# Bias rows as bf16 products of three exact parts, and packing ahead of the key spread, in a graph layer with sliced attention

**Trace summary.** How to read it: one execution, slowest core, us unless ns; L and a number is a source line. 1 busy time by engine, 2 the same in 40 slices (tenths; PEclk the granted TensorE clock), 3 DMA queues, 4 the chain that set the end, 5 groups by cost and what they waited for, 6 DMA issues and landing times.

```text
span 4013.0 us, 52801 instructions
## 1 busy us (share of the span) xinstructions
PE 3354.4 (84%) x13834; PEld 2308.3 (58%) x13834; DVE 3364.6 (84%) x5724; ACT 1851.5 (46%) x5380; POOL 2885.6 (72%) x3066
## 2 busy tenths in 40 slices
PE   3889888788888888878888888878888888888887
PEld 2566654566555665556555565555655566555555
DVE  6899978898888889888898888988888888988653
ACT  3445545454445454554454554544544545443220
POOL 5777777777777777777777777777777777777720
PEclk7999988899888999889998999889988899988997
DMA  7555555566656566566665566656665666655522
GB/s 253 163 178 180 174 181 179 168 192 196 201 182 196 187 205 201 184 191 192 202 205 178 185 194 208 191 188 189 199 213 179 193 190 205 194 176 187 165 82 89
DMA packets 335577, 743.92 MB, mean 185 GB/s; under 512 B 70458, under 2 KB 186813, under 8 KB 317886
## 3 DMA queue, kind: packets, MB, share of 16 engines
q0 software_dynamic: 144672, 395.24, 33.6%
q1 hardware_dynamic: 171550, 307.93, 22.3%
q10 hardware_dynamic: 19072, 37.50, 2.7%
HBM read 656.50 MB, written 83.89 MB: 184 GB/s over the span
## 4 chain that ended last, share of the span: by engine, by line
PE 45%; DVE 21%; DVEq 16%; POOL 6%; issue 6%; ACT 3%; DMA 1%; SPq 1%; ACTq 0%; POOLq 0%
PE bank L1270 22%; DVEq L812 11%; POOL sb_gathered L617 6%; PE bank L1242 4%; PE bank L1338 4%; DVE sb_pick_sel L682 3%; PE bank L1222 3%; DVE sb_top_keys L641 3%; DVE sb_keys L646 3%; PE bank L1339 2%; DVEq L846 1%; DVE sb_cand L646 1%; PE bank L1412 1%; PE bank L1232 1%; DVE sb_head_neg L778 1%
## 5 line engine op out<-in xcount | busy, mean ns | idle before, releaser
L617 POOL DMA_INDIRECT sb_gathered<-normed_table,sb_indices x3014 | 2875.5, 954 | 961.5 <-issue 937.1
L810 DVE TENSOR_REDUCE sb_agg_f<-sb_gathered 128x256 f32<-128x6144 f32 (+1 forms) x128 | 1352.0, 10562 | 0.4 <-issue 0.2
L1270 PE MATMUL bank<-sb_pick_table,sb_pick_sel 128*128 128x256 f32 x5952 | 1307.9, 379 | 4.2 <-DVE sb_pick_sel L682 4.2
L1270 PEld LDWEIGHTS bank<-sb_pick_table,sb_pick_sel 128*128 128x128 f32 x5952 | 1122.3, 190 | 152.2 <-DMA sb_pick_table<-normed_table 4.6
L1099 ACT ACTIVATE sb_h_t<-bank 128x512 f32<-128x512 f32 x128 | 76.4, 597 | 1037.0 <-PE bank L1313 1037.0
L1054 ACT ACTIVATE sb_mask<-sb_adj_t 128x2048 bf16<-128x2048 int32 x128 | 506.0, 3953 | 102.6 <-ACT sb_swt_out L1076 68.9
L682 DVE TENSOR_TENSOR sb_pick_sel<-bank,sb_pick_id 128x2048 f32<-128x2048 f32 (+1 forms) x128 | 417.0, 3258 | 4.0 <-PE bank L1251 2.3
L1318 PE MATMUL bank<-sb_gnn_w,sb_h_t 128*128 128x256 f32 x1024 | 308.9, 454 | 88.1 <-ACT sb_h_t L1099 88.1
L1065 ACT ACTIVATE sb_sw<-bank,sb_head_neg 128x64 f32<-128x64 f32 x1024 | 305.2, 326 | 109.4 <-DVE sb_head_neg L778 108.8
L1242 PE MATMUL bank<-sb_sw,sb_xn 128*128 128x512 f32 x512 | 333.5, 788 | 0.0
L1338 PE MATMUL bank<-sb_wlog,sb_xn_t 128*128 128x512 f32 x512 | 257.5, 625 | 60.6 <-ACT sb_xn_t L1110 60.6
(11 more groups left out here) (209 smaller groups left out, 3957.6 us busy)
## 6 DMA issues: line engine op xcount, KB each, us to landing
sb_adj_t<-in_adj SPq DMA_DIRECT2D x128, 1024.0 KB
sb_gathered<-normed_table,sb_indices POOLq DMA_INDIRECT x3014
turned_weights<-sb_swt_out ACTq DMA_DIRECT2D x128, 256.0 KB, 2.6
sb_sw_cur<-turned_weights SPq DMA_DIRECT2D x112, 256.0 KB, 4.0
sb_x_t<-in_x SPq DMA_DIRECT2D x128, 128.0 KB
sb_xn_t<-normed_table SPq DMA_DIRECT2D x128, 128.0 KB, 3.7
sb_pick_table<-normed_table SPq DMA_DIRECT2D x8, 2048.0 KB, 8.6
x_rows<-sb_x SPq DMA_DIRECT2D x128, 128.0 KB, 1.9
```

Source lines behind the costliest of these rows:

```text
L617: pool.indirect_dma_start(out=gathered[:, s, k * C:(k + 1) * C], out_offset=None, in_=tables[own], in_offset=bass.IndirectOffsetOnAxis(ap= ...
L810: v.tensor_reduce(agg_f[:, :], gathered[:, s, 0:rows * C].rearrange("p (k c) -> p c k", k=rows), AX_X, ALU.max).then_inc(gather_free, 1)
L1270: last = mm(dst[:, C:2 * C], pick_sel[:, j, k * P:(k + 1) * P], pick_table[:, j, :], start=(j == 0), stop=(j == TILES - 1))
```

**Starting point.**

| what | us |
|---|---|
| median of 3 runs | 4024.03 |
| lowest and highest | 4019.97, 4025.64 |
| profiled execution, its own time | 4014.96 |
| its span in the trace | 4013.0 |
| TensorE busy (PE) | 3354.4 (84%) |
| VectorE busy (DVE) | 3364.6 (84%) |
| GpSimd busy (POOL) | 2885.6 (72%) |
| ScalarE busy (ACT) | 1851.5 (46%) |

**Task.**

```python
agg = max over the first 25 neighbours of layernorm(x); max(agg, 0) if a row has <= 25 neighbours
x = x + relu(concat(layernorm(x), agg) @ gnn_W + gnn_b)
xn = layernorm(x)
xm = (xn @ W_x.T + b_x), 8 heads of 64
sw = softmax((xm @ W_slice.T + b_slice) / max(temperature, 1e-6))        # 8 heads x 64 slices
st = (fx.T @ sw) / (sum of sw + 1e-5), fx = xn @ W_fx.T + b_fx
ot = hydra(st)                                                            # a small mixer over 64 slices
x = x + (sw @ ot) @ out_w.T + out_b
```

**Patch.** Both bias rows are kept as three bf16 parts in rows 0, 32 and 64 of `bias16`, each the rest that the parts before it leave; the rows between are multiplied by zero rows of `ones16`. The parts are added by one bf16 product of 65 rows. The parts are made once, on VectorE, from rows broadcast over 65 partitions. Packing for the tile five ahead moves from behind `pick_rows` to ahead of `spread_keys`, and the masks and the adjacency loads run one tile further ahead. At the start the first adjacency tile is loaded first, the loads of tiles 3 and 4 are issued among the weights, and the first normalisation moves from VectorE to ScalarE.

```diff
+        PART_ROWS = 65
+        ones16 = sb("ones16", [P, P], BF16)
+        bias16 = sb("bias16", [P, DI + C], BF16)
...
         def _(sp):
+            sp.dma_start(adj_t[:, :], adj_rows[0:P, :]).then_inc(adj_landed, 16)
             for k in range(TILES // CHUNK):
...
-            sp.dma_start(adj_t[:, :], adj_rows[0:P, :]).then_inc(adj_landed, 16)
...
-                (wg_b, gnn_b),
+                (agg_f[0:PART_ROWS, :], gnn_b[0, :].partition_broadcast(PART_ROWS)),
...
+                if j == 2:
+                    load_adjacency(3)
+                if j == 5:
+                    load_adjacency(4)
                 sp.dma_start(dst, src).then_inc(weights_landed, 16)
-            for m in range(3, 6):
+            for m in (5, 6):
                 load_adjacency(m)
...
-                    if exists(n + 6):
+                    if exists(n + 7):
-                        sp.wait_ge(adj_used, n + 6)
+                        sp.wait_ge(adj_used, n + 7)
...
         def _(v):
...
-            for m in range(TILES):
-                last = v.tensor_scalar(first_x[:, m, :], first_x[:, m, :], first_mv[:, m, 0:1], first_rstd[:, m:m + 1],
-                                       ALU.subtract, ALU.mult)
+            v.scalar_tensor_tensor(out=first_shift, in0=first_mv[:, :, 0], scalar=-1.0, in1=first_rstd,
+                                   op0=ALU.mult, op1=ALU.mult).then_inc(first_shift_ready, 1)
...
-            v.tensor_tensor(blog.rearrange("p (h g) -> p h g", h=H),
-                            bank[5][0:1, :].rearrange("p (h g) -> p h g", h=H),
-                            rtemp[0:1, :].unsqueeze(2).to_broadcast([1, H, G]), ALU.mult)
+            v.tensor_tensor(sw[0:PART_ROWS, :].rearrange("p (h g) -> p h g", h=H),
+                            bank[5][0:PART_ROWS, :].rearrange("p (h g) -> p h g", h=H),
+                            rtemp[0:PART_ROWS, :].unsqueeze(2).to_broadcast([PART_ROWS, H, G]), ALU.mult)
+            v.memset(ones16[:, :], 0.0)
+            v.drain()
+            for row in (0, 32, 64):
+                v.memset(ones16[row:row + 1, :], 1.0)
             v.wait_ge(weights_landed, 16 * N_WEIGHTS)
+            for whole, c0, c1 in ((sw, 0, DI), (agg_f, DI, DI + C)):
+                rest, parts = whole[0:PART_ROWS, :], bias16[0:PART_ROWS, c0:c1]
+                v.tensor_copy(parts, rest)
+                v.drain()
+                v.tensor_tensor(rest, rest, parts, ALU.subtract)
+                v.drain()
+                v.tensor_copy(bias16[32:64, c0:c1], whole[32:64, :])
+                v.tensor_copy(bias16[64:65, c0:c1], whole[64:65, :])
+                v.drain()
+                v.tensor_tensor(whole[64:65, :], whole[64:65, :], bias16[64:65, c0:c1], ALU.subtract)
+                v.drain()
+                v.tensor_copy(bias16[64:65, c0:c1], whole[64:65, :])
...
         def _(act):
...
+            make_mask(0)
+            act.wait_ge(eps_ready, 1)
...
+            for m in range(TILES):
+                last = nc.scalar.activation(first_x[:, m, :], first_x[:, m, :], ACT.Identity, scale=first_rstd[:, m:m + 1],
+                                            bias=first_shift[:, m:m + 1])
...
-            for m in range(5):
+            for m in range(1, 6):
                 make_mask(m)
...
-                    if exists(n + 5):
-                        make_mask(n + 5)
+                    if exists(n + 6):
+                        make_mask(n + 6)
...
         def _(pe):
...
-                    mm(bank[4][:, 0:C], ones[64:65, :], wg_b, start=False, stop=True).then_inc(gnn_psum, 1)
+                    mm(bank[4][:, 0:C], ones16[0:PART_ROWS, :], bias16[0:PART_ROWS, DI:DI + C], start=False, stop=True).then_inc(gnn_psum, 1)
                     two_next = not mixing if s == 0 else next_two(i, mixing)
                     if exists(n + 1):
                         pe.wait_ge(keys_ready, n + 5 if exists(n + 4) else TOTAL)
                         if finish:
                             pe.wait_ge(out_ready, ending[-1][0] + 3)
+                        if exists(n + 5):
+                            pack_bits(n + 5)
                         spread_keys(n + 1, 1 - s, two_next)
...
-                    mm(bank[5][:, :], ones[0:1, :], blog, start=False, stop=True).then_inc(logits_psum, 1)
+                    mm(bank[5][:, :], ones16[0:PART_ROWS, :], bias16[0:PART_ROWS, 0:DI], start=False, stop=True).then_inc(logits_psum, 1)
                     if exists(n + 1):
                         own_rows(n + 1, 1 - s, p + s + 1)
                         pick_rows(n + 1, b + 1 if isinstance(i, int) and i == PAIRS - 1 and s == 1 else b, two_next)
-                    if finish:
-                        pe.wait_ge(out_ready, ending[-1][0] + 3)
-                    if exists(n + 5):
-                        pack_bits(n + 5)
-                    else:
-                        pe.wait_ge(keys_ready, TOTAL)
                     if mixing:
                         mix_steps(b, i, s, 2)
```

More of the change, by code:

```diff
@@ L79, in adj_ffn @@
         eps_col = sb("eps_col", [P, 1])
-        zeros = sb("zeros", [1, C])
+        zeros = sb("zeros", [1, P])
         pack = sb("pack", [P, SEG, P], BF16)
@@ L91, in adj_ffn @@
         bias_rows = sb("bias_rows", [P, CONV])
-        blog, convb = bias_rows[0:1, 0:DI], bias_rows[32:33, :]
-        wg_b = bias_rows[64:65, 0:C]
+        convb = bias_rows[32:33, :]
         bout = sb("bout", [P, C])
+        PART_ROWS = 65
+        ones16 = sb("ones16", [P, P], BF16)
+        bias16 = sb("bias16", [P, DI + C], BF16)
         wfx = sb("wfx", [P, 2, DI])
@@ L98, in adj_ffn @@
         rtemp = sb("rtemp", [P, H])
-        slice_pair = sb("slice_pair", [P, P])
-        b_slice2 = sb("b_slice2", [1, P])
         bx_col = sb("bx_col", [P, 4])
@@ L154, in adj_ffn @@
         swt_out = sb("swt_out", [P, DI])
+        slice_pair, b_slice2 = swt_out[:, 0:P], swt_out[0:1, P:2 * P]
         sw_cur = sb("sw_cur", [P, 2, DI])
@@ L193, in adj_ffn @@
         first_rstd = gathered[:, 1, TILES * 8:TILES * 9]
+        first_shift = gathered[:, 1, TILES * 9:TILES * 10]
         gathered_flat = gathered[:, :, :].rearrange("p s c -> p (s c)")
@@ L225, in adj_ffn @@
         const_step = sem("const_step")
+        eps_ready = sem("eps_ready")
+        first_shift_ready = sem("first_shift_ready")
         dve_consts = sem("dve_consts")
@@ L355, in over_batches_by_table @@
             pairs(eng, B - 2, MIX_PAIRS, pair, True, 0, True)
-            with eng.Fori(0, MIX_PAIRS) as i:
+            with eng.Fori(0, MIX_PAIRS - 1) as i:
                 pair(B - 1, i, 0, True, 1, False)
-            for i in range(MIX_PAIRS, PAIRS):
-                pair(B - 1, i, 0, True, 1, True)
+            for i in range(MIX_PAIRS - 1, PAIRS):
+                pair(B - 1, i, 0, True, 1, i >= MIX_PAIRS)
         def next_two(i, mixing):
@@ L393, in _ @@
                              ).then_inc(first_x_landed[k], 16)
-            sp.dma_start(adj_t[:, :], adj_rows[0:P, :]).then_inc(adj_landed, 16)
             sp.wait_ge(dve_consts, 1)
             for j in range(2):
-                sp.dma_start(tables[j][N:ROWS, :], zeros[:, :]).then_inc(zero_rows_stored, 16)
+                sp.dma_start(tables[j][N:ROWS, :].rearrange("r (k c) -> r k c", c=P),
+                             zeros[:, :].unsqueeze(1).to_broadcast([1, C // P, P])).then_inc(zero_rows_stored, 16)
             sp.dma_start(x_t[:, 0, :], x_rows[0:P, :]).then_inc(x_landed[0], 16)
@@ L421, in _ @@
             chunks = "(m p) c -> p m c"
-            for dst, src in (
+            for j, (dst, src) in enumerate((
                 (wg[:, :, :], gnn_w.rearrange(chunks, p=P)),
-                (wg_b, gnn_b),
+                (agg_f[0:PART_ROWS, :], gnn_b[0, :].partition_broadcast(PART_ROWS)),
                 (wfx[:, :, :], wfx_t.rearrange(chunks, p=P)),
@@ L441, in _ @@
                 (bout[:, :], out_b[0, :].partition_broadcast(P)),
-            ):
+            )):
+                if j == 2:
+                    load_adjacency(3)
+                if j == 5:
+                    load_adjacency(4)
                 sp.dma_start(dst, src).then_inc(weights_landed, 16)
-            for m in range(3, 6):
+            for m in (5, 6):
                 load_adjacency(m)
@@ L518, in pair @@
                         store_normed(i, s, p, prepare, own)
-                    if exists(n + 6):
-                        sp.wait_ge(adj_used, n + 6)
-                        sp.dma_start(adj_t[:, :], adj_rows[bass.ds((n + 6) * P, P), :]).then_inc(adj_landed, 16)
+                    if exists(n + 7):
+                        sp.wait_ge(adj_used, n + 7)
+                        sp.dma_start(adj_t[:, :], adj_rows[bass.ds((n + 7) * P, P), :]).then_inc(adj_landed, 16)
                     if prepare == 1:
@@ L560, in wait_steps @@
                 pool.wait_ge(const_step, steps[0])
+            pool.memset(eps_col[:, :], LN_EPS).then_inc(eps_ready, 1)
             stepped(pool.memset(ident[:, :], 0.0))
@@ L566, in _ @@
```

(27 more changed lines are left out.)

**Effect.** Change in run time: -0.41%.

The changed kernel took 4007.94 us (median of 8 runs, 4002.83 to 4013.28) against 4024.84 us for the kernel before (median of 8, 4018.78 to 4031.32). The ratio is 0.9959, with a 95% interval of 0.995 to 0.9969: faster, but by 17 us where 65 were forecast, and outside the stated range. The two profiled executions stand closer than the medians: 4014.96 and 4007.34 us. So the two traces hold 7.6 of the 17 us; the rest is that the profiled execution before was quicker than any of its timed ones.

What follows compares the result with a forecast made beforehand. TensorE and VectorE taking turns were taken to set the pace. Gains of 63 and 10 (biases), 20 (packing) and 5 us (start) made 98; two thirds, 65, off 4024 gave 3959 us, range 3915 to 3995.

Steps and rivals of the forecast that it cites:

- the premise that TensorE and VectorE take turns: Where the change acts, the two engines were said to alternate, TensorE holding 45% of the chain's span.
- the last factor: Final step of the sum: two thirds of the 98 us kept, 65 us, giving 3959 us.
- the 98 us of removed TensorE work: Sum of gains: 63 us logits bias, 10 us other bias, 20 us packing, 5 us start.
- the bias products at 73 us: Logits bias L1339 on the chain from 80 to about 17 us, gaining 63; other bias L1319 gaining 10 us.
- Packing and the start: Half of packing's 40 us on the chain gone, 20 us, plus 5 us net from earlier adjacency loads: 25 us.
- The discount for VectorE: Where VectorE sets a tile's pace, savings become longer TensorE waits for its maximum; two thirds of 98 us kept.
- the 5 us net at the start: Earlier adjacency loads mostly remove a 10.90 us wait; bias splitting on VectorE and normalising on ScalarE give some back.
- The feared way to be slower: Packing ahead of key spread delays VectorE's selection 0.87 us per tile, 111 us in all: about 4037 us; slower 0.05.

**Why the prediction was wrong.**

**The main cause.** GpSimd's stream of gathers was a floor that the sum left out. Each of the 3014 gathers takes 0.95 us and 0.30 us of issue (idle time that nothing in the profile releases), 1.25 us from one start to the next, in 94% of the cases before and 95% after: 3768 us in all. With 31 us ahead of the first gather and 166 us behind the start of the last, the kernel before could not have gone under a span of 3964 us, where it took 4013.0, while those two ends and the number of gathers stay. The whole room was 49 us. An execution's own time is 2 us longer than its span, so the forecast of 3959 us lay 7 us under the floor. Shown by taking two gathers a tile from both kernels: the change then brought 131.5 us (3988.71 to 3857.18 us), against 17 us with all of them. With all gathers kept at half their bytes the changed kernel still took 4002.0 us, so it is GpSimd's time for each gather and not the bytes moved that sets the floor.

**What was left above the floor.** The bare floor allows 3966 us and the changed kernel took 4008. From the first gather's start to the last it took 3812.4 us, 46 more than 3013 distances of 1.25 us. Some 16 of them lie in three breaks of the stream, two ahead of 128 us and one at 3808, and some 30 in distances a little over 1.25 us; the kernel before had 23 and 27. What lengthens these distances is not shown. Of the 7.5 us between the two traces, 3.9 are the earlier first gather and 4.2 the shorter stream, and the end grew by 0.6.

**The step that failed** is the premise that TensorE and VectorE take turns and set the pace, with no term for GpSimd's gathers, and with it the last factor, that two thirds of the 98 us of removed TensorE work would arrive. 17 us arrived. The row for the right sum stood on the page of the kernel before, in part 5:

```profile
L617 POOL DMA_INDIRECT sb_gathered<-normed_table,sb_indices x3014 | 2875.5, 954 | 961.5 <-issue 937.1
```

2875.5 us busy and 937.1 us of idle time that nothing released ("issue") are 3812.6 us; 19.4 of them lie ahead of the first gather, which leaves 3793 us of a 4013.0 us span. Read by the 72% of part 1, GpSimd looked like the third engine; with its issue gaps it was 95% taken. The Trainium skill, in Perfetto Trace Analysis, section Identifying the Most-Contended Engine, takes the engine with the highest occupancy, the time spent executing slices, as the bottleneck. By that rule VectorE at 84% would come ahead of GpSimd at 72%; the runs decide for GpSimd, since its gaps are part of each gather's price.

**What the chain did not say.** TensorE had 45% of the chain of waits before and the gathers 6%, because TensorE and VectorE came last at most meetings, by little: with two gathers fewer a tile the kernel before gained only 33 us. The chain names who came last, and not how close the next one was.

**What the removed work was worth.** The prediction put the bias products at 73 us on the chain, from 1.05 to 0.22 us for the logits bias. The new product does take 0.22 us there, and with two gathers fewer a tile the products alone brought 78 us (3988.71 us without them, 3910.83 with them). This term was right in size but had nowhere to go. Packing and the start were put at 25 us; with as few gathers, what is left beside the products was 54 us, so this term was half of what came. How those 54 us are split between packing, masks and start was not tried.

**The discount for VectorE.** The saving was expected to turn in part into waiting for VectorE's maximum. It did: TensorE's wait for it grew from 25.7 to 98.7 us in the 1000 us from 1500 to 2500. But VectorE was itself waiting for gathered rows, 167.7 us over the span where it had waited 33.9. With two gathers fewer a tile TensorE's wait for the maximum still grew over the whole span, from 91.6 to 169.6 us, and yet 131.5 us arrived, more than the whole 98. So the wait was foreseen, but a third off for it was not borne out.

**The start.** The adjacency load that the chain waited 10.90 us for is now waited for 8.93 us, and the one after it 8.36 us where it was 4.88; the first long run of picks on the chain begins at 85.42 us where it began at 85.85. So the 5 us net at the start of TensorE's work did not come. The first gather begins 3.9 us earlier (26.7 against 30.6 us), and that counts, being the start of the floor.

**The feared way to be slower**, packing in front of the key spread holding back VectorE's selection, did not come: VectorE waited 5.9 us in all for the key spread in the changed kernel.

**What to carry to other kernels.**

Before a saving on one engine is summed, the least time of every other stream is worked out from the trace: instructions times the distance from one start to the next, and not the busy share, plus what lies ahead of the first and behind the last. Where two limits lie within 1% of each other, as the gathers and the rest did here, a saving on one of them shows little of itself: here the change alone brought 17 us, fewer gathers alone 33, and both together 165 (4022.08 to 3857.18 us). A cut of both at once shows what each is worth. The next gain would lie in fewer gathers, since only then does the change's 131.5 us show. No run here tried to fetch the rows by other means; the shortened kernels left them out, and a row that TensorE picks costs it work of its own (the 32 products that fetch one neighbour for each row of a tile took 6.91 us in the kernel before).

**What the runs showed of the hardware.**

An indirect gather of 128 rows costs GpSimd the same with rows of 1 KB and of 512 B: 955 and 956 ns busy on average, and 0.30 us to the next. The Trainium skill, in Perfetto Trace Analysis, section DMA Instruction — SWDGE (GPSIMD), says that the profiled end of such an instruction is when the last of GpSimd's DSPs has written its descriptors and not when the data has moved; the trace agrees, as 395 MB and 198 MB give the same duration.

TensorE's granted clock fell in a wait. In the changed kernel TensorE stood idle for 14.1 us up to 548.9 us, waiting for VectorE's maximum; the granted clock was 0.96 on average from 530 to 540 us, 0.50 from 540 to 555 (the lower of its two levels, 1.2 of 2.4 GHz) and 1.00 from 560 to 567. The mean was 0.909 before, where TensorE was idle for 659 us in all, 0.888 after, with 836 us, and 0.906 in the changed kernel with two gathers fewer a tile, with 715 us. The order is not strict: the bias products alone, with as few gathers, had 0.894 at 737 us. The products behind the wait (L1352) took 502 ns on average where they had taken 454; no run here shows what that cost by itself.
